# A graph layer on one core: window rows kept whole in SBUF, and the router's logits and later steps one block later

**Profiler page.** How to read it: one execution, slowest core, us unless ns; L and a number is a source line. 1 busy time by engine, 2 the same in 40 slices (tenths; PEclk the granted TensorE clock), 3 DMA queues, 4 the chain that set the end, 5 groups by cost and what they waited for, 6 DMA issues and landing times.

```text
span 1557.7 us, 36917 instructions
## 1 busy us (share of the span) xinstructions
PE 1355.2 (87%) x9886; PEld 1200.4 (77%) x9886; DVE 1201.2 (77%) x4175; ACT 656.7 (42%) x1382; POOL 660.7 (42%) x841
## 2 busy tenths in 40 slices
PE   0679988998799568999999999999999999992995
PEld 0567777776678458999999998999998999991774
DVE  6979998995699656778877777877787877772774
ACT  0133334333344334444444444444444444441673
POOL 4779999986455571112111121121121111122676
PEclk9989999999899878999999999999999999995998
DMA  9930000001100120000000000000000000008561
GB/s 192 260 82 20 20 20 20 21 21 30 31 0 0 31 86 21 9 7 7 7 13 7 7 7 7 7 13 7 7 7 7 7 10 10 7 7 178 158 183 45
DMA packets 65973, 61.45 MB, mean 39 GB/s; under 512 B 22684, under 2 KB 60564, under 8 KB 65935
## 3 DMA queue, kind: packets, MB, share of 16 engines
q1 hardware_dynamic: 53199, 41.20, 11.1%
q0 software_dynamic: 12736, 19.80, 4.3%
HBM read 30.97 MB, written 34.04 MB: 42 GB/s over the span
## 4 chain that ended last, share of the span: by engine, by line
PE 56%; DVE 2%; issue 1%; DMA 1%; POOL 1%; ACT 0%; DVEq 0%; POOLq 0%; ACTq 0%
PE ps L850 20%; PE ps L851 19%; PE ps L840 9%; PE ps L972 3%; PE ps L981 2%; PE ps L962 2%; PE ps L870 1%; DVE x_sb L1167 1%; PE ps L860 1%; DMA tokens_in<-x_sb,slot_u 1%; POOL out L585 0%; DVE cr L1164 0%; DVE cm L1162 0%; PE ps L881 0%; DMA raw<-y_table,wix 0%
## 5 line engine op out<-in xcount | busy, mean ns | idle before, releaser
L850 PE MATMUL ps<-y_hi,cnt_T 128*126 128x258 f32 x2600 | 708.7, 305 | 46.9 <-DVE x_sb L1167 23.8
L851 PE MATMUL ps<-y_lo,cnt_T 128*126 128x256 f32 x2600 | 654.0, 283 | 0.0
L669 ACT CAST cnt_T<-ps 128x512 fp32r<-128x512 f32 x650 | 379.5, 588 | 436.1 <-PE ps L840 433.4
L850 PEld LDWEIGHTS ps<-y_hi,cnt_T 128*126 128x126 f32 x2600 | 495.0, 190 | 64.0 <-DVE x_sb L1167 31.5
L851 PEld LDWEIGHTS ps<-y_lo,cnt_T 128*126 128x126 f32 x2600 | 494.2, 190 | 0.0
L1153 DVE TENSOR_SCALAR oht<-iota_b,routed 128x128 bf16<-128x128 bf16 x1300 | 341.9, 263 | 99.1 <-PE ps L840 75.1
L1155 DVE TENSOR_SCALAR ohs<-iota_b,routed 128x256 bf16<-128x256 bf16 x1300 | 377.4, 291 | 0.2 <-issue 0.2
L840 PE MATMUL ps<-ohs,oht 128*128 128x256 bf16 x1300 | 253.9, 280 | 8.2 <-DVE ohs L1155 8.2
L743 PEld LDWEIGHTS ps<-vals,ohr 128*128 128x128 bf16 x832 | 82.5, 149 | 55.1 <-issue 42.9
L743 PE MATMUL ps<-vals,ohr 128*128 128x50 bf16 x832 | 92.0, 281 | 36.1 <-DVE ohr L1062 36.1
L560 POOL DMA_INDIRECT tokens_in<-x_sb,slot_u x50 | 63.5, 1271 | 125.6 <-DVE slot_u L1235 98.9
(11 more groups left out here) (195 smaller groups left out, 2198.2 us busy)
## 6 DMA issues: line engine op xcount, KB each, us to landing
tokens_in<-nobody SPq DMA_DIRECT2D x2, 5200.0 KB, 42.1
xs<-tokens_in SPq DMA_DIRECT2D x40, 260.0 KB, 2.8
y_table<-yz SPq DMA_DIRECT2D x50, 125.0 KB
x_sb<-in_x SPq DMA_DIRECT2D x1, 5600.0 KB
w_sb<-in_w SPq DMA_DIRECT2D x1, 2048.0 KB, 19.3
out<-ys,xs POOLq DMA_INDIRECT x80
raw<-y_table,wix POOLq DMA_INDIRECT x52, 2.8
tokens_in<-x_sb,slot_u POOLq DMA_INDIRECT x50, 4.0
```

Source lines behind the costliest of these rows:

```text
L669: act.copy(cnt_T[par][:].rearrange("p t h n -> p (t h n)"), ps[:, par, :]).then_inc(a_cn, 1)
L850: pe.matmul(ps[0:NB + 1, 2 + h, 0:D + 2], w, y_hi[:, g, :], start=(first and t == 0), stop=False)
L851: mm = pe.matmul(ps[0:NB + 1, 2 + h, 0:D], w, y_lo[:, g, :], start=False, stop=(last and t == 1))
```

**Starting point.**

| what | value |
|---|---|
| median of three runs (lowest to highest) | 1561.23 us (1559.27 to 1562.95) |
| the profiled execution's own time | 1560.0 us |
| its span in the profile | 1557.7 us |
| TensorE busy (matmul) | 1355.2 us, 87% of the span |
| VectorE busy | 1201.2 us, 77% |
| ScalarE busy | 656.7 us, 42% |
| GpSimd busy | 660.7 us, 42% |
| DMA | 61.45 MB, mean 39 GB/s, 22684 of 65973 packets under 512 B |

**Task.**

```python
xn = layernorm(x)                                   # x: 6250 x 256
agg = segment_sum(xn[src], dst); cnt = ...          # 106250 edges; the kernel sums by the edge's other end
gnn  = xn @ W1.T + b1 + (agg / max(cnt, 1)) @ W2.T + b2
mix  = linear_attention(xn, Wq, Wkv, Wproj)         # 8 heads, elu + 1, no softmax
x1   = x + gnn + mix
idx  = argmax(layernorm(x1) @ router_w.T + router_b)     # 32 experts, one for each token
h    = relu(layernorm(x1) @ W1e[idx] + b1e[idx])         # 256 -> 64
out  = x1 + relu(h @ W2e[idx] + b2e[idx])                # 64 -> 256
```

**Change tried.** All 52 windows are gathered, by GpSimd between the steps of the attention, into a buffer that holds every one (`y_raw`); the low parts are written over it, even windows by VectorE and odd ones by GpSimd. The ring of one-hot matrices goes from 4 to 8. A block's columns of the routing table are copied to a fixed place first (`columns`). The logits of block i-2 are made after the second `count` of block i, ahead of the wait for the means; choice, ranks, pages and slots follow in block i, so they lie one block later than before, and the last block is followed by those of the last two. The experts' weights are laid out by the host as the kernel holds them (biases in the same tensor), and are loaded over the window parts: the second matrix during the last block, the first after it.

```diff
-RING = 4
+RING = 8
+        y_raw = routing.enter_context(nc.sbuf_tensor("y_raw", [128, NG, D], F32))[:]
+        routing.close()
+        y_lo = sb("y_lo", [128, NG, D], F32R)[:]
...
+            with sp.If(fast == 1):
+                sp.wait_ge(pe_d, (NI - 1) * QP + (W1_AT + 1) // 2)
...
-            sp.wait_ge(x1_ready, 1)
-            for c in range(2):
-                sp.dma_start(w1_sb[:, c], w1[:, c * 128:(c + 1) * 128].rearrange("e p h -> p e h")).then_inc(s_ew, 16)
-            sp.dma_start(w2_sb[0:H, :, 0:D], w2.rearrange("e h d -> h e d")).then_inc(s_ew, 16)
-            sp.dma_start(w2_sb[H:H + 1, :, 0:D], b2.rearrange("e d -> () e d")).then_inc(s_ew, 16)
-            sp.dma_start(b1_sb[:], b1).then_inc(s_ew, 16)
+            sp.dma_start(w2_sb, w2).then_inc(s_ew, 16)
+            with sp.If(fast == 1):
+                sp.wait_ge(pe_d, NI * QP)
+            sp.dma_start(w1_sb, w1).then_inc(s_ew, 16)
...
+            def window(g):
+                gp.sem_inc(alone_gp, 1)
+                gp.indirect_dma_start(y_raw[:, g, :], None, y_table,
+                                      bass.IndirectOffsetOnAxis(ap=window_ix[:, g:g + 1], axis=0)).then_inc(w_in[g // WL], 16)
...
-                for place in range(RAW // 4):
-                    windows(0, place)
-            run(gp, G, [(0, q_add), (4, add_attention)], peel=6)
+            gp.wait_ge(v_m, 1)
+            gp.wait_ge(a_rv, NG)
+                for step in range(G + 4):
+                    if step < G:
+                        q_add(step, step % 2)
+                    for g in range(step * 2, min(step * 2 + 2, NG)):
+                        window(g)
+                    if step >= 4:
+                        add_attention(step - 4, step % 2)
...
-                with gp.Fori(1, NG // RAW) as r:
-                    for place in range(RAW // 4):
-                        windows(r, place)
+                for q in range(QP):
+                    g = 2 * q + 1
+                    gp.wait_ge(a_hi, g + 1)
+                    gp.tensor_tensor(y_lo[:, g, :], y_raw[:, g, :], y_hi[:, g, 0:D].bitcast(F32), ALU.subtract).then_inc(p_lo, 1)
...
                 root(g)
                 if g:
+                    expert_ids(g - 1)
+                    slots(g - 1)
                     send(g - 1)
-                expert_ids(g)
-                slots(g)
...
                     if q == 1 and not windows:
+                        if older:
+                            logits(i - 2)
                         pe.wait_ge(v_ev, i)
...
-                        if q == 10:
+                        if q == 10 and older:
+                            ranks(i - 2)
+                        if q == 14:
                             turn(i - 1)
-                        if q == 13:
-                            logits(i - 1)
-                        if q == 19:
-                            ranks(i - 1)
...
+            def columns(i):
+                wait(v, v_o, i * QP)
+                v.tensor_copy(cols[:], routed[:, :, bass.ds(i, 1), :].rearrange("p k a g -> p k (a g)")).then_inc(v_cols, 1)
+                v.wait_ge(v_cols, i + 1)
...
-                        if q == 8:
+                        if q == 6 and older:
+                            choose(i - 2)
+                        if q == 11:
                             norm2(i - 1)
-                        if q == 10 and older:
+                        if q == 15 and older:
+                            pages(i - 2)
+                        if q == 19 and older:
                             place(i - 2)
-                        if q == 17:
-                            choose(i - 1)
-                        if q == 24:
-                            pages(i - 1)
...
                 stats(NI - 1)
+                choose(NI - 2)
+                norm2(NI - 1)
+                pages(NI - 2)
                 place(NI - 2)
-                norm2(NI - 1)
                 choose(NI - 1)
                 pages(NI - 1)
                 place(NI - 1)
```

More of the change, by code:

```diff
@@ L25 @@
 NE, H = 32, 64
+W1_AT = -(-NE * (D + 1) // D)
 PG = 80
@@ L32 @@
 XB = 8
-RAW = 12
+WL = 8
 AHEAD = 4
@@ L95, in ring, with gps_layer @@
     return q % RING if q < QP - TAIL else RING + q - (QP - TAIL)
-def gps_layer(nc, x, src, dst, wkv, wyz, wq, wproj, bias3, rw, rb, w1, b1, w2, b2, out):
+def gps_layer(nc, x, src, dst, wkv, wyz, wq, wproj, bias3, rw, rb, w1, w2, out):
     y_table = nc.dram_tensor("y_table", [N, D], F32).ap()
@@ L117, in gps_layer, with rt @@
         fits = sb("fits", [1, 1], I32)
-        raw = sb("raw", [128, RAW, D])[:]
-        wix = sb("wix", [128, RAW // 4, 4], U32)[:]
+        cols = sb("cols", [128, 2, NG])
+        routing = ExitStack()
+        def rt(name, shape, dt=F32):
+            return routing.enter_context(nc.sbuf_tensor(name, shape, dt))[:]
+        blk, vs, vd, rank = (rt(n, [128, EC], BF16) for n in ("blk", "vs", "vd", "rank"))
+        nobody = rt("nobody", [128, XR])
+        base_f = rt("base_f", [128, NG])
+        win_f = rt("win_f", [128, NG])
+        iota_i = rt("iota_i", [128, NW], BF16)
+        iota_r = rt("iota_r", [128, 128 * GC], BF16)
+        restart = rt("restart", [128, NW], BF16)
+        ident_b = rt("ident_b", [128, 128], BF16)
+        before = rt("before", [128, 128], BF16)
+        ones_f = rt("ones_f", [128, 128])
+        ohI = [rt(f"ohI{k}", [128, NW], BF16) for k in range(2)]
+        pre = [rt(f"pre{k}", [128, NW], BF16) for k in range(2)]
+        prod = [rt(f"prod{k}", [128, NW]) for k in range(2)]
+        vals = [rt(f"vals{k}", [128, 2, NI, GC], BF16) for k in range(2)]
+        ohr = [rt(f"ohr{k}", [128, 128, GC], BF16) for k in range(2)]
+        top = rt("top", [128, 4])
+        good = rt("good", [128, 4])
+        bias_sb = rt("bias_sb", [128, 3, D])
+        bias = rt("bias", [128, D])
+        biast = bias_sb[:, 0]
+        st = rt("st", [NB, 2, 6])
+        mv = rt("mv", [NB, 2, 2])
+        ve = rt("ve", [NB, 2])
+        rs = rt("rs", [NB, 2])
+        xn = rt("xn", [NB, 2, D])
+        xt_h = rt("xt_h", [128, 2, 2, NB], F32R)
+        xt_l = rt("xt_l", [128, 2, 2, NB], F32R)
+        kx = rt("kx", [NB, 2, D])
+        kf = rt("kf", [NB, 2, D])
+        vv = rt("vv", [NB, 2, D + 2])
+        hm0 = rt("hm0", [128, 128])
+        routing.close()
+        y_raw = routing.enter_context(nc.sbuf_tensor("y_raw", [128, NG, D], F32))[:]
+        routing.close()
+        y_lo = sb("y_lo", [128, NG, D], F32R)[:]
         phase = ExitStack()
@@ L138, in gps_layer @@
         xnT = pb("xnT", [128, 2, N])
[L139 to L155, removed]
         yz = pb("yz", [NB, 2, 2 * D])
@@ L167, in gps_layer @@
         wp_sb = pb("wp_sb", [128, 2, D])
[L168 to L180, removed]
         cx = pb("cx", [128, 2, 129])
@@ L184, in gps_layer @@
         hmask = pb("hmask", [128, 128])
-        hm0 = pb("hm0", [128, 128])
         ksb = pb("ksb", [128, 2, 128])
@@ L223, in gps_layer @@
         y_hi = pb("y_hi", [128, NG, D + 2], F32R)
-        y_lo = pb("y_lo", [128, NG, D], F32R)
         cnt_T = [pb(f"cnt_T{k}", [128, 2, 2, 128], F32R) for k in range(2)]
@@ L244, in gps_layer @@
         phase.close()
-        w1_sb = pb("w1_sb", [128, 2, NE, H])
-        w2_sb = pb("w2_sb", [H + 1, NE, D + 1])
-        b1_sb = pb("b1_sb", [H, NE])
+        flat = y_raw.rearrange("p g d -> p (g d)")
+        w2_sb = flat[0:H + 1, 0:NE * (D + 1)].rearrange("p (e d) -> p e d", d=D + 1)
+        w1_sb = flat[:, W1_AT * D:W1_AT * D + 2 * NE * H].rearrange("p (c e h) -> p c e h", c=2, h=H)
         xs = pb("xs", [128, XB, 2, XR])
@@ L287, in gps_layer @@
             "r_oh", "r_pre", "pe_rk", "r_prod", "r_r", "r_ohr", "p_val", "pe_rt", "a_rv", "r_ready"))
-        w_ix, a_hi, v_lo, v_o, pe_a, a_cn, pe_d, v_cm, v_cr, v_ev, x1_ready = (sem(n) for n in (
-            "w_ix", "a_hi", "v_lo", "v_o", "pe_a", "a_cn", "pe_d", "v_cm", "v_cr", "v_ev", "x1_ready"))
+        p_lo, a_hi, v_lo, v_o, pe_a, a_cn, pe_d, v_cm, v_cr, v_ev, x1_ready = (sem(n) for n in (
+            "p_lo", "a_hi", "v_lo", "v_o", "pe_a", "a_cn", "pe_d", "v_cm", "v_cr", "v_ev", "x1_ready"))
+        v_cols = sem("v_cols")
         p_one, b_rc, b_x1, q_c = sem("p_one"), sem("b_rc"), sem("b_x1"), sem("q_c")
@@ L343, in _ @@
             sp.dma_start(rb_sb[:], rb.rearrange("n -> () n").to_broadcast([128, NE])).then_inc(s_rt, 16)
-            sp.wait_ge(x1_ready, 1)
-            for c in range(2):
-                sp.dma_start(w1_sb[:, c], w1[:, c * 128:(c + 1) * 128].rearrange("e p h -> p e h")).then_inc(s_ew, 16)
-            sp.dma_start(w2_sb[0:H, :, 0:D], w2.rearrange("e h d -> h e d")).then_inc(s_ew, 16)
-            sp.dma_start(w2_sb[H:H + 1, :, 0:D], b2.rearrange("e d -> () e d")).then_inc(s_ew, 16)
-            sp.dma_start(b1_sb[:], b1).then_inc(s_ew, 16)
+            fast = sp.value_load(fits[0:1, 0:1], min_val=0, max_val=1)
+            with sp.If(fast == 1):
+                sp.wait_ge(pe_d, (NI - 1) * QP + (W1_AT + 1) // 2)
```

(95 more changed lines are left out.)

**Forecast.** The prediction took the window gathers to bound the first block and TensorE the later ones, with GpSimd becoming the attention's limit. Its terms: 1561 - 33 + 3 - 21 - 2 = 1508 us, range 1491 to 1526.

**Effect.** New time over old: 0.9606, so faster.

The changed kernel takes 1499.93 us (median; 1499.58 to 1502.66) against 1562.09 us before in the same comparison: a ratio of 0.9606, with a 95% interval of 0.9585 to 0.9627. Its profiled execution has a span of 1497.8 us, against 1557.7 us before.

What follows compares the result with a forecast made beforehand.

Steps and rivals of the forecast that it cites:

- First block: First block: fed almost like a later one once gathers leave it, about 43 us with ScalarE casting two windows; minus 33 us.
- Attention: Attention stage: taking in all 52 gathers makes GpSimd the limit, plus 11 us, less some 8 us; plus 3 us.
- the 8 us taken off: Attention start: twelve gathers no longer run ahead of the first additions, of which some 8 us held up TensorE.
- The 11 us added for GpSimd's load: Attention stage: 52 gathers add 65 us, GpSimd comes to about 125 us and takes over as the limit; plus 11 us.
- Other blocks: Later blocks: logits move into TensorE's 1.04 us boundary wait and hardly lengthen it; 23 times 0.9 us, minus 21 us.
- the router's later steps: Later blocks: these steps have slack on VectorE, busy for 636.7 of 803.5 us.
- Tail: Kernel's end: last scatter lands some 6 us sooner, block 23's added steps cost about 4 us; minus 2 us.
- The 4 us set against it: Kernel's end: block 23's choosing, pages and slots are added to the last chain, about 4 us.
- The way to end slower: Attention: gathers delay GpSimd's replies, 4.6 us steps become 7, 25 steps lose 60 us, about 1568 us; slower: 0.03.

**Why the prediction was right, and where it was not.**

The main cause of the gain is the place of the gathers. Before, 40 of the 52 gathers ran in the first block, and that block lasted 76.5 us against 33.5 us for a later one; now all run in the attention stage and it lasts 45.4 us, 31.1 us less, while the attention did not get longer. With the gathers put behind the attention again (and nothing else changed against a run with the low parts on VectorE) the kernel took 1528.49 us instead of 1501.42, and its first block 79.7 us. The second cause is the logits' place: with them in the middle of TensorE's stream the kernel took 1523.85 us instead of 1499.93.

The four terms of the prediction add up to minus 53 us, and the spans of the two profiles differ by minus 59.9. The two large terms came out 1.9 us short each; the attention came out 6.7 us and the tail 3.6 us better than forecast. So the forecast of 1508 us missed by only 8 us in part because errors cancel.

- **First block, predicted minus 33 us, measured minus 31.1.** The mechanism was right. The prediction had ScalarE as its next limit; it is VectorE. In the steady part of the first block VectorE goes without a break, and a step lasts 1.44 us. Splitting the low parts between VectorE and GpSimd, which the prediction counted as help, gave nothing: with all of them on VectorE the block took 45.0 us and the kernel 1501.42 us, because each low part on GpSimd stretched one VectorE instruction from 0.25 or 0.28 us to about 0.7. The Trainium skill ("SBUF — State Buffer", section "Who interferes with whom") says that a VectorE instruction in a 2-port mode and a GpSimd instruction lock each other out of a shared port pair for the whole instruction; this trace agrees, with 0.64 us of GpSimd work inside each stretched instruction, though no run here shows the mode that the instruction was in.
- **Attention, predicted plus 3 us, measured minus 3.7.** This is the step that failed: the mechanism was right, but one term was too large. GpSimd did take over as the limit, with a step of 4.88 us where it was 4.6, and the 8 us taken off for gathers that held the first additions up were right: TensorE waited 7.94 us for them before. The 11 us added for GpSimd's load were not. With all gathers put behind the attention, the stage lasted 122.8 us from its first addition on, and 128.1 us with all of them inside: they cost about 5 us. The prediction had set GpSimd's 125 us (59.7 us of its own and 65 us for 52 gathers) against the 114 us of a stretch that begins 18 us into the stage, as if all gathers fell into that stretch; in the changed kernel eight of them are issued in the 18 us before it. About 5 us less 8 us is the minus 3.7 that was measured, within a microsecond.
- **Other blocks, predicted minus 21 us, measured minus 19.1.** The mechanism was right: with the logits ahead of the wait for the means, TensorE's wait at the boundary is 0.25 us instead of 1.04, and a block takes 32.71 us instead of 33.49. The gain is 0.78 us a block, not 0.9, because the logits and the wait left behind them take 0.96 + 0.25 = 1.21 us where the wait alone took 1.04: 0.17 us of the logits is not hidden, where the prediction counted 0.05. With the logits in the middle of the stream a block took 33.64 us, 0.93 us more than in the changed kernel; 0.15 us of that is a wait for late one-hot matrices, which the kernel before did not have. The first of the 24 blocks, which has no logits in it any more, gives about 1 us besides. That the router's later steps would not hold TensorE up was right: within these blocks the trace lists no wait of TensorE but that for the means. The deeper ring of one-hot matrices had no part in the gain: with 4 instead of 8 the kernel took 1501.21 us.
- **Tail, predicted minus 2 us, measured minus 5.6.** The last scatter of tokens to their expert's pages lands in 3.89 us instead of 10.20, the 6 us of the prediction. The 4 us set against it for the choice, pages and slots of block 23 (the last but one), which now come behind the last block, did not come: from the last means to the issue of the last scatter the chain takes 17.97 us (1350.10 to 1368.07) against 17.84 before (1403.90 to 1421.74), since the last block's transposes and logits on TensorE and ScalarE go on beside those steps. The early start of one load, which the prediction named as one reason for the earlier landing, is a small part of it: with both loads of weights late the scatter still landed in 5.07 us and the kernel took 1502.79 us. What is left, about 5 us, is put down to the new layout of the weights; that was not tried by itself.
- **The way to end slower** was a gather between the additions that delays each attention step to 7 us. A step came to 4.88 us against 4.6, so the limit did move to GpSimd, but at the price of 0.3 us a step.

**What to carry to other kernels.**

Work that one stage waits for can move into an earlier stage when the engine that issues it has slack there; compare its busy time with the whole stage, from its true start. An idle wait at a fixed point of a loop is a place for short work of the same engine whose inputs are ready by then, at the price of doing it one turn later: 0.96 us of logits cost some 0.2 us when they stand in front of a 1.04 us wait, and 1.03 us in a block when they stand behind it. Giving half of an elementwise job to GpSimd is no gain where, as here, VectorE is stalled for about as long as that half would have taken it.

**What was not expected of the hardware.**

With the logits behind the wait, TensorE's granted clock fell in the second and third of the 24 blocks and from there in every fourth, each time right behind the boundary, though each boundary is the same work: TensorE idle for 1.2 us, then 1.05 us of eight small products. The clock averaged 0.64 in the 3.7 us behind one such boundary and 1.00 behind the next, and such a block took 35.3 us instead of 33.74. With 1.04 us of idleness alone (logits in the stream), or with the logits inside the wait, no block showed it: 1.00 in all 24. So 1.05 us of small products, put directly behind 1.2 us of idleness, cost 11 us in seven blocks beyond their own length. Why it was every fourth is not shown.

A VectorE one-hot instruction of 0.25 or 0.28 us took 0.62 to 0.73 us when a GpSimd subtraction of 0.64 us ran beside it, in each step of the first block where the two met.
